# Attention scores of a tile issued on TensorE as two halves instead of one run, in a fused transformer kernel on eight cores

## The chip, the cores and the metric

The kernel runs on one Trainium2 chip, as the same program on all 8 cores, with different data on each. No core talks to another. The metric is device time in microseconds of the slowest core. One core has a matmul engine (TensorE, in the profile PE, with its weight loads apart as PEld), a vector engine (VectorE, DVE), a scalar engine (ScalarE, ACT), a general engine (GpSimd, POOL) and a queue engine that issues transfers (SyncE, SP). Each engine works through its own list of instructions in order and waits for the others by semaphores.

## The reference

The input is 2048 tokens of 128 numbers. Around one causal attention stand two stacks ("blocks") of six layers each. One layer is local attention with 16 heads of 64 numbers and windows of 32 tokens, and then a feed-forward part:

```python
def attn_layer(x, Wqkv, qs, ksc, Wo):
    q, k, v = heads_of(x @ Wqkv)             # 16 heads x 64
    q = l2norm(q) * qs;  k = l2norm(k) * ksc
    q, k = rotary(q), rotary(k)
    sim = einsum('bhwie,bhwje->bhwij', windows(q), window_and_the_one_before(k)) * 8
    attn = softmax(where(mask, -max, sim))   # 32 queries x 64 keys in each window
    return merge(einsum('bhwij,bhwje->bhwie', attn, v2)) @ Wo

def ffn_layer(x, g, bln, W1, b1, W2, b2):
    xn = layernorm(x) * g + bln
    a, gate = split(xn @ W1 + b1)
    return a * gelu(gate) @ W2 + b2

for i in range(6):
    x = attn_layer(shift_tokens(x), ...) + x
    x = ffn_layer(shift_tokens(x), ...) + x
```

The whole is `x + 0.5*stack(layernorm(x))`, then `+ attention(layernorm(x))`, then `+ 0.5*stack(layernorm(x))` again. Every core computes what its own last 256 tokens need.

## The kernel before

**Tiles and steps.** The first block treats each of its 6 layers as 16 tiles of 128 tokens, 96 tiles in all. They go through a software pipeline of six stages: in one step of the pipeline, `full_step(at)`, every engine works on up to six tiles, `at[0]` the youngest and `at[5]` the oldest. The tile of stage 2 is the one whose scores are computed. The order inside a step is written out by hand for each engine, as a list of `run(...)` calls. The second block computes only the last 4, later 3, tiles of each layer (21 tiles in all), in a longer hand-written order, `layer_step`. Between the blocks stand a normalisation and the causal attention.

**One step of TensorE in the first block** runs, in this order: projections and transposes for the tiles of stages 1 to 4, the statistics of the layer norm, `transpose_p` of stage 3 twice, `scores` of stage 2 (line 361), `spread` of stage 4 (line 438, a transpose that lays 1/deviation over the partitions), `project_qk(at[0], 0)` and `project_qk(at[0], 1)` (lines 333 to 335, three matmuls each), `ffn_gate` of stage 4 (line 443), `p_times_v` of stage 3 (line 399), `project_qk(at[0], 3)`, `ffn_up` (line 443 again), `project_out` (line 412), `ffn_down` (line 465) and `transpose_q(at[1], 0)`.

**The scores** of a tile are two mask products (line 369) and 64 small products (line 375), which the profile records as 128 matmuls with 128 weight loads. The loop's outermost index `j` goes over four groups of two head pairs. The heads of even and odd rank go into two PSUM banks, so each bank is complete only when the last group is done. `scores` waits for both halves of the transposed queries and keys (`qt_done[0..1]`, `kt_done[0..1]`, which ScalarE's `place_q` at line 602 and `place_k` at line 622 set), for the halo of the keys and for the two banks, and counts up `s_done` once, at its last product.

**Who needs the scores.** VectorE's `row_max(at[2], 0)` and `row_max(at[2], 1)` (line 883) wait for `s_done`. In VectorE's list `over_deviation(at[4])` (line 938) stands between these two. It needs `spread` and makes `fxn`, for which TensorE's `ffn_gate` waits. `project_qk(at[0], ...)` waits for `x_lo` (POOL line 1137), which follows on the rounding of x on DVE (line 853). `spread` waits for `ln_inv` (POOL line 1178). On ScalarE, `place_q`, `place_k` and `halo` of the next tile wait until the scores have been read.

**Weights.** For every layer whose successor needs them, six of the 16 steps also round a chunk of the next layer's weights on DVE (line 831) and split it on POOL (line 837). That is so in all six layers of the first block, 36 of 96 steps. On DVE the rounding stands ahead of the rounding of x.

Of the kernel before, what the change touches and what calls it, by code (L numbers as in the profile page):

```python
# [28 lines left out]
P = 128  # L29
TILE = 128  # L30
WINDOW = 32
DH = 64
PAIRS = 8
HALVES = 2
# [18 lines left out]
def bass_macaron(nc, x_t, keep, pad, real, w_qkv, w_o, w_1, w_2, vecs, qk_scales, trig, rebase, mask, ident, causal,  # L53
# [9 lines left out]
    with ctx:  # L63
# [101 lines left out]
        v_done, tq_done, tk_done = (  # L165
            [sem(f"{s}{i}") for i in range(2)] for s in ("v_done", "tq_done", "tk_done"))
        tp_done = [sem(f"tp_done{i}") for i in range(2)]
        s_done, pv_done = (sem(s) for s in ("s_done", "pv_done"))
        qk_done, = (
            [sem(f"{s}{i}") for i in range(4)] for s in ("qk_done",))  # L170
        wo_done, mean_done, var_done, spread_done = (
# [153 lines left out]
        def pe_block(pe, blk):  # L325
# [30 lines left out]
                transpose(bank, qk[:, 2 + h, :]).then_inc(tk_done[h], 1)  # L356


            def scores(b):
                if not b.first:  # L360
                    pe.wait_ge(halo_done, b.n - b.L + 1)
                for h in range(HALVES):
                    done(pe, qt_done[h], b)
                    done(pe, kt_done[h], b)
                out = [take_bank(pe, b.bank.s[i], (sub_done[i], b.n + 2)) for i in range(2)]
                which = 0 if b.first else 1 if b.t % 2 else 1 + b.t // 2
                for i in range(2):
                    rows = slice(DH * i, DH * (i + 1))
                    nc.tensor.matmul(out[i][:, :].rearrange("p (j k) -> p j k", k=P), spreadb[rows, :],
                                     maskb[rows, which, :].unsqueeze(1).broadcast_to([DH, PPH, P]),  # L370
                                     start=True, stop=False, skip_group_check=True)
                for j, u, wl, s, i in itertools.product(range(PPH), range(2), range(2), range(2), range(2)):
                    rows, pr, w = slice(DH * i, DH * (i + 1)), 2 * j + s, 2 * u + wl
                    place = WINDOW * (2 * wl + s)
                    last = nc.tensor.matmul(  # L375
                        out[i][place:place + WINDOW, j * P + u * 64:j * P + u * 64 + 64],
                        qT[rows, pr, WINDOW * w:WINDOW * (w + 1)], kT[rows, pr, WINDOW * w:WINDOW * w + 64],
                        start=False, stop=(j == PPH - 1 and u == 1), skip_group_check=True)
                last.then_inc(s_done, 1)

            def transpose_p(c, h):
                done(pe, pn_done[h], c)
# [86 lines left out]
            def full_step(at):  # L469
                run(at[1], project_qk, 2)  # L470
                run(at[2], transpose_k, 1)
                run(at[4], mean)
                run(at[3], project_v, 1)
                run(at[2], transpose_k, 0)
                run(at[3], project_v, 0)
                run(at[2], transpose_q, 1)
                run(at[4], variance)
                run(at[3], transpose_p, 1)
                run(at[3], transpose_p, 0)
                run(at[2], scores)  # L480
                run(at[4], spread)
                run(at[0], project_qk, 0)
                run(at[0], project_qk, 1)
                run(at[4], ffn_gate)
                run(at[3], p_times_v)
                run(at[0], project_qk, 3)
                run(at[4], ffn_up)
                run(at[3], project_out)
                run(at[4], ffn_down)
                run(at[1], transpose_q, 0)  # L490

            def layer_step(at):
                run(at[1][1], project_qk, 0)
                run(at[2][2], spread)
                run(at[1][1], project_qk, 2)
                run(at[1][1], project_qk, 1)
                run(at[1][0], transpose_q, 0)
                run(at[2][2], ffn_gate)
                run(at[2][3], p_times_v)
                run(at[2][2], ffn_up)  # L500
                run(at[1][1], project_qk, 3)
                run(at[1][0], transpose_q, 1)
                run(at[1][0], transpose_k, 0)
                run(at[2][3], project_out)
                run(at[1][0], transpose_k, 1)
                run(at[2][2], ffn_down)
                run(at[1][0], scores)
                run(at[2][3], mean)
                run(at[1][2], project_qk, 0)
                run(at[2][3], variance)  # L510
                run(at[1][0], project_v, 0)
                run(at[1][2], project_qk, 1)
                run(at[1][0], project_v, 1)
                run(at[2][3], spread)
                run(at[1][2], project_qk, 2)
                run(at[2][3], ffn_gate)
                run(at[2][3], ffn_up)
                run(at[1][1], transpose_k, 0)
                run(at[1][2], project_qk, 3)
                run(at[1][1], transpose_k, 1)  # L520
                run(at[1][1], transpose_q, 0)
                run(at[2][3], ffn_down)
                run(at[1][0], transpose_p, 0)
                run(at[1][1], transpose_q, 1)
                run(at[1][1], project_v, 1)
                run(at[1][1], project_v, 0)
                run(at[1][0], transpose_p, 1)
                run(at[1][1], scores)
                run(at[1][3], project_qk, 1)
                run(at[1][0], p_times_v)  # L530
                run(at[1][3], project_qk, 0)
                run(at[1][3], project_qk, 2)
                run(at[1][3], project_qk, 3)
                run(at[1][2], transpose_k, 0)
                run(at[1][0], project_out)
                run(at[1][2], transpose_q, 1)
                run(at[1][2], transpose_k, 1)
                run(at[1][2], transpose_q, 0)
                run(at[1][1], transpose_p, 1)
                run(at[1][2], project_v, 1)  # L540
                run(at[1][1], transpose_p, 0)
                run(at[1][2], scores)
                run(at[1][0], mean)
                run(at[1][1], p_times_v)
                run(at[1][0], variance)
                run(at[1][2], project_v, 0)
                run(at[1][0], spread)
                run(at[1][1], project_out)
                run(at[1][0], ffn_gate)
                run(at[1][3], transpose_k, 0)  # L550
                run(at[1][1], mean)
                run(at[1][0], ffn_up)
                run(at[1][3], transpose_q, 0)
                run(at[1][3], transpose_k, 1)
                run(at[1][3], transpose_q, 1)
                run(at[1][1], variance)
                run(at[1][0], ffn_down)
                run(at[1][2], transpose_p, 0)
                run(at[1][2], transpose_p, 1)
                run(at[1][1], spread)  # L560
                run(at[1][3], scores)
                run(at[0][0], project_qk, 0)
                run(at[0][0], project_qk, 1)
                run(at[1][1], ffn_gate)
                run(at[1][1], ffn_up)
                run(at[1][2], p_times_v)
                run(at[1][3], project_v, 1)
                run(at[1][1], ffn_down)
                run(at[0][0], project_qk, 2)
                run(at[0][0], project_qk, 3)  # L570
                run(at[1][2], project_out)
                run(at[1][3], project_v, 0)
                run(at[1][2], mean)
                run(at[1][3], transpose_p, 0)
                run(at[1][3], transpose_p, 1)
                run(at[1][2], variance)
# [11 lines left out]
        def act_block(act, blk):  # L588
# [9 lines left out]

            def place_q(b, h):
                done(act, tq_done[h], b)  # L600
                before(act, s_done, b)
                nc.scalar.activation(qT[:, h * PPH:(h + 1) * PPH, :],  # L602
                                     banks[b.bank.q[h]][:, :].rearrange("p (j t) -> p j t", t=TILE),
                                     ACT.Copy).then_inc(qt_done[h], 1)
# [1 line left out]
            def halo(b):  # L606
                if b.first:
                    return
                before(act, s_done, b)
                for h in range(HALVES):  # L610
                    before(act, kt_done[h], b)
                if b.n == 1:
                    act.wait_ge(ld_rest, REST_LOADS * 16)
# [2 lines left out]

            def place_k(b, h):
                done(act, tk_done[h], b)
                before(act, s_done, b)
                if not b.first:  # L620
                    act.wait_ge(halo_done, b.n - b.L + 1)
                nc.scalar.activation(kT[:, h * PPH:(h + 1) * PPH, WINDOW:],
# [217 lines left out]
        def dve_block(dve, blk):  # L840
# [37 lines left out]
                nc.vector.tensor_reduce(ssq[:, i, :], heads(sq[:, i % 2, :]), AX_X, ALU.add).then_inc(ssq_done[i], 1)  # L878

            def row_max(c, h):  # L880
                done(dve, s_done, c)
                before(dve, sub_done[h], c)
                nc.vector.tensor_reduce(mx[:, h, :], heads(banks[c.bank.s[h]][:, :]), AX_X, ALU.max)\  # L883
                    .then_inc(max_done[h], 1)
# [760 lines left out]
        def dve_causal(dve):  # L1645
# [19 lines left out]
            for i in range(FIRST_Q, TILES):  # L1665
# [14 lines left out]
                if r >= 1:  # L1680
# [6 lines left out]

        X_LOADS, MASK_LOADS, TABLE_LOADS, REST_LOADS = 3, 4, 1, 1

        PE_SEMS = [*qk_done, *v_done, *tq_done, *tk_done, s_done, *tp_done, pv_done, wo_done, mean_done,  # L1690
                   var_done, spread_done, gate_done, up_done, down_done, n_mean, n_var, n_spread, c_proj, c_s,
                   c_t, c_o, c_ot]
        ACT_SEMS = [halo_done, log_done, guess_done, *sq_done, *qt_done, *kt_done, *exp_done, *vt_done, *pt_done, ot_done, fsq_done,
# [211 lines left out]
```

## Time and profile before

| what | value |
|---|---|
| time, median of 3 runs | 2204.91 us (2202.18 to 2213.4) |
| span of the profiled execution, slowest core (core 5) | 2199.0 us |
| spans of all cores in it | 2173.9 to 2199.0 us |
| PE busy in the span | 2008.7 us, 91% |
| DVE / POOL / ACT busy | 1816.4 / 1727.6 / 1680.0 us (83% / 79% / 76%) |
| DMA queue share | q1 16.5%, instruction queues 0.8% and 0.2% of 16 engines |
| tiles through `scores` | 96 in the first block, 21 in the second |

The profile shows one execution; its own time is known as its span, 2199.0 us, which lies 5.9 us under the median of the timed runs. Busy time of an engine is the time in which it has an instruction under way. The bracket at the end of a line of the timeline is the time that the engine stood idle just before it, with who released it. "issue" there means that nothing which the profile shows was being waited for. Line numbers are those of the kernel before. The first block fills the span from about 56 to 1620 us.

### The profile page before, as it was taken

The page shows a single profiled execution, that of the slowest core. Times are in us where ns is not written, and L with a number is a line of the kernel's source. Part 1 is how long each engine was busy: PE and PEld are TensorE (multiplying, and loading weights), DVE is VectorE, ACT ScalarE, POOL GpSimd, SP SyncE. Part 2 cuts the span into 40 slices and gives each one's busy share as a digit, 9 for nine tenths or more (in the row PEclk, how much of TensorE's full clock was granted, in tenths as well). Part 3 has the DMA queues.
Part 4 walks back from the last instruction along what each step waited for, and adds up shares of the span by engine and source line. Part 5 has one row for each costly group of instructions (what it writes and reads, how often), then busy time and mean ns, then how long its engine had stood idle before and what let it go on. Part 6 is the DMA issues. An engine that isn't in the chain of part 4 may idle for free. (4 is left out here: it accounts for less than half of the span.)

```text
span 2199.0 us, 88365 instructions; the slowest of 8 cores (2173.9 to 2199.0 us)
## 1 busy us (share of the span) xinstructions
PE 2008.7 (91%) x32725; PEld 1708.4 (78%) x32725; DVE 1816.4 (83%) x4311; ACT 1680.0 (76%) x3203; POOL 1727.6 (79%) x2187
## 2 busy tenths in 40 slices
PE   4899999999999999999999999999987878998887
PEld 3688888888888888888888788888874567776676
DVE  6799989889989889998999899899943478877765
ACT  1688888888888888888888889888862356776665
POOL 4898888888889888898889888898840188888664
PEclk7999999999999999999999999999996889999999
DMA  5112112121121211212111211112110011112111
GB/s 157 33 44 69 44 41 65 39 67 44 43 61 40 75 40 40 65 41 70 46 50 51 72 43 48 54 43 71 38 40 15 0 50 54 50 58 75 38 42 30
DMA packets 68921, 112.52 MB, mean 51 GB/s; under 512 B 9898, under 2 KB 39218, under 8 KB 66835
## 3 DMA queue, kind: packets, MB, share of 16 engines
q1 hardware_dynamic: 68500, 106.86, 16.5%
q8 instruction: 269, 4.41, 0.8%
q14 instruction: 152, 1.25, 0.2%
HBM read 46.93 MB, written 0.13 MB: 21 GB/s over the span
## 5 line engine op out<-in xcount | busy, mean ns | idle before, releaser
L1145 POOL TENSOR_TENSOR qk<-raw,scratch 128x512 f32<-128x512 f32 x468 | 589.9, 1279 | 24.9 <-DVE scratch L869 12.3
L1184 POOL TENSOR_TENSOR qk<-qk,inv 128x512 f32<-128x512 f32 x468 | 475.6, 1046 | 1.5 <-POOL inv L1172 1.0
L596 ACT ACTIVATE scratch<-bank 128x512 f32<-128x512 f32 x468 | 280.2, 600 | 154.5 <-PE bank L335 129.5
L869 DVE TENSOR_TENSOR scratch<-bank,tab 128x256 f32<-128x256 f32 x936 | 343.1, 412 | 66.1 <-POOL qk L1145 53.6
L333 PE MATMUL bank<-w_hi,x_hi 128*128 128x512 f32 x702 | 338.5, 482 | 31.1 <-POOL x_lo L1137 17.9
L1190 POOL TENSOR_TENSOR scratch<-scratch,rinv 128x512 f32<-128x512 f32 x234 | 240.0, 1045 | 107.1 <-DVE rinv L900 107.1
L859 DVE TENSOR_TENSOR raw<-bank,tab 128x512 f32<-128x512 f32 x468 | 317.0, 679 | 6.3 <-issue 4.2
L878 DVE TENSOR_REDUCE sums<-scratch 128x8 f32<-128x512 f32 x468 | 314.6, 676 | 3.7 <-ACT scratch L596 3.6
L345 PE MATMUL bank<-identf,qk 128*128 128x128 f32 x1872 | 283.4, 277 | 24.1 <-POOL qk L1184 16.8
L585 ACT ACT_TABLE_LOAD x224 | 287.4, 1283 | 6.4 <-issue 2.3
L654 ACT ACTIVATE pT<-bank 64x512 f32<-64x512 f32 x468 | 278.2, 594 | 16.6 <-PE bank L345 11.1
L345 PEld LDWEIGHTS bank<-identf,qk 128*128 128x128 f32 x1872 | 224.7, 142 | 84.2 <-POOL qk L1184 36.0
L334 PE MATMUL bank<-w_lo,x_hi 128*128 128x512 f32 x702 | 288.0, 410 | 1.0 <-issue 1.0
L335 PE MATMUL bank<-w_hi,x_lo 128*128 128x512 f32 x702 | 287.7, 410 | 0.2 <-issue 0.2
L399 PE MATMUL bank<-pT,v_area 128*64 128x64 f32 x7488 | 250.2, 226 | 4.6 <-issue 4.5
L399 PEld LDWEIGHTS bank<-pT,v_area 128*64 128x64 f32 x7488 | 233.2, 140 | 25.4 <-issue 24.9
L412 PE MATMUL bank<-oT,wo 128*128 128x128 f32 x1872 | 231.3, 277 | 3.5 <-ACT oT L665 3.5
L412 PEld LDWEIGHTS bank<-oT,wo 128*128 128x128 f32 x1872 | 220.5, 193 | 7.5 <-ACT oT L665 4.1
L883 DVE TENSOR_REDUCE mx<-bank 128x8 f32<-128x512 f32 x234 | 159.1, 685 | 74.9 <-PE bank L375 74.5
L602 ACT ACTIVATE qT<-bank 128x512 f32<-128x512 f32 x234 | 144.4, 620 | 91.3 <-PE bank L345 91.3
L375 PE MATMUL bank<-kT,qT 64*32 64x64 f32 x14976 | 179.6, 227 | 37.0 <-issue 37.0
L443 PEld LDWEIGHTS bank<-fxn,w 128*128 128x128 f32 (+1 forms) x1404 | 189.2, 186 | 28.1 <-DVE fxn L938 6.0
(121 smaller groups left out, 3838.9 us busy)
## 6 DMA issues: line engine op xcount, KB each, us to landing
v_area<-v_area SPq DMA_DIRECT2D x234, 192.0 KB, 2.5
wraw<-w_qkv_dram SPq DMA_DIRECT2D x12, 1536.0 KB, 6.9
v_area<-v_area SPq DMA_DIRECT2D x105, 128.0 KB, 2.4
trig_sb<-trig_dram SPq DMA_DIRECT2D x96, 128.0 KB, 2.4
wo<-w_o_dram SPq DMA_DIRECT2D x12, 512.0 KB, 4.7
w<-w_dram SPq DMA_DIRECT2D x12, 341.0 KB
w<-w_dram SPq DMA_DIRECT2D x12, 128.0 KB
xm<-x_t_dram SPq DMA_DIRECT2D x1, 1024.0 KB, 4.8
```

Source lines behind the costliest of these rows:

```text
L333: nc.tensor.matmul(out[:, :], hi, w_part(w_hi, a.L, k), start=True, stop=False)
L334: nc.tensor.matmul(out[:, :], hi, w_part(w_lo, a.L, k), start=False, stop=False)
L335: return nc.tensor.matmul(out[:, :], lo, w_part(w_hi, a.L, k), start=False, stop=True)
L345: last = nc.tensor.transpose(bank[:, j * P:(j + 1) * P], src[:, j * P:(j + 1) * P], identf[:, :])
L399: last = nc.tensor.matmul(banks[d.bank.o[wl]][64 * i:64 * i + 64, pr * 64:(pr + 1) * 64], src[:, pr // PPH, first_col:first_col + DH], pT[ ...
L412: last = nc.tensor.matmul(bank[:, 0:TILE], wo[:, d.L % 2, pr, :], oT[:, pr, :], start=(pr == 0), stop=(pr == PAIRS - 1))
L585: nc.scalar.preload_act_table_set(name)
L859: nc.vector.tensor_tensor(heads(cosp[:, i, :]), heads(banks[a.bank.qk[i]][:, :]), over_heads(tab[:, i // 2 * 2, :]), ALU.mult).then_inc(co ...
L869: last = nc.vector.tensor_tensor(heads(sinp[:, i, :])[:, :, o * half:(o + 1) * half], heads(banks[a.bank.qk[i]][:, :])[:, :, (1 - o) * hal ...
L878: nc.vector.tensor_reduce(ssq[:, i, :], heads(sq[:, i % 2, :]), AX_X, ALU.add).then_inc(ssq_done[i], 1)
L1145: nc.gpsimd.tensor_tensor(qk[:, i, :], cosp[:, i, :], sinp[:, i, :], ALU.add).then_inc(rope_done[i], 1)
L1184: nc.gpsimd.tensor_tensor(heads(qk[:, i, :]), heads(qk[:, i, :]), per_head(rnorm[:, i, :]), ALU.mult).then_inc(norm_done[i], 1)
```

## The change

`scores(b)` becomes `scores(b, h)`. Half 0 takes the waits for the halo and the two banks, and for `qt_done[0]` and `kt_done[0]`, issues the two mask products, and then the products of the first four head pairs. Half 1 waits for `qt_done[1]` and `kt_done[1]` and issues the products of the last four. Each half counts up its own semaphore. Everything that waited for `s_done` now waits for the half that it concerns, or for both (`row_max`, `halo`). In the first block `spread(at[4])` and `project_qk(at[0], 0)` stand between the halves; in the second block the halves follow one another at all four places. No other engine's order changes.

```diff
-            def scores(b):
-                if not b.first:
-                    pe.wait_ge(halo_done, b.n - b.L + 1)
-                for h in range(HALVES):
-                    done(pe, qt_done[h], b)
-                    done(pe, kt_done[h], b)
-                out = [take_bank(pe, b.bank.s[i], (sub_done[i], b.n + 2)) for i in range(2)]
+            def scores(b, h):
+                out = [banks[b.bank.s[i]] for i in range(2)]
+                if h == 0:
+                    if not b.first:
+                        pe.wait_ge(halo_done, b.n - b.L + 1)
+                    for i in range(2):
+                        take_bank(pe, b.bank.s[i], (sub_done[i], b.n + 2))
+                done(pe, qt_done[h], b)
+                done(pe, kt_done[h], b)
+                if h == 0:
+                    ...
-                for j, u, wl, s, i in itertools.product(range(PPH), range(2), range(2), range(2), range(2)):
+                half = range(h * PPH // HALVES, (h + 1) * PPH // HALVES)
+                for j, u, wl, s, i in itertools.product(half, range(2), range(2), range(2), range(2)):
...
-                last.then_inc(s_done, 1)
+                last.then_inc(s_done[h], 1)
...
-                run(at[2], scores)
+                run(at[2], scores, 0)
                 run(at[4], spread)
                 run(at[0], project_qk, 0)
+                run(at[2], scores, 1)
                 run(at[0], project_qk, 1)
...
             def place_q(b, h):
                 done(act, tq_done[h], b)
-                before(act, s_done, b)
+                before(act, s_done[h], b)
...
             def row_max(c, h):
-                done(dve, s_done, c)
+                for half in range(HALVES):
+                    done(dve, s_done[half], c)
```

## Rows read from the trace of the kernel before

**Rows 1.** Page, part 1: busy time, share of span and instructions.

```profile
PE 2008.7 (91%) x32725; PEld 1708.4 (78%) x32725; DVE 1816.4 (83%) x4311; ACT 1680.0 (76%) x3203; POOL 1727.6 (79%) x2187
```

**Rows 2.** Windows: stretch, length, busy (count) PE PEld DVE ACT POOL, clock, DMA.

```profile
55.79:1603.30 1547.51, 1481.05 (x25800) 1290.45 (x25800) 1400.04 (x3322) 1323.98 (x2517) 1355.27 (x1726) 0.99 0.18 51
1047.81:1063.40 15.59, 15.44 (x276) 13.61 (x276) 14.65 (x36) 14.24 (x28) 13.95 (x19) 1.00 0.16 46
434.97:451.58 16.61, 15.90 (x277) 13.64 (x277) 15.57 (x37) 14.18 (x28) 15.29 (x20) 1.00 0.15 42
284.91:302.60 17.69, 15.55 (x276) 13.68 (x277) 14.53 (x36) 14.19 (x28) 13.74 (x19) 1.00 0.14 40
1013.18:1032.12 18.94, 16.93 (x275) 14.93 (x276) 14.61 (x36) 14.29 (x28) 13.72 (x19) 0.91 0.13 37
```

**Rows 3.** Timeline, one step: start, duration, engine, line, operation, count, [idle, releaser].

```profile
1046.85 0.65 ACT L602 ACTIVATE qT<-bank 128x512 f32<-128x512 f32 x1
...
1047.81 0.39 PE L369 MATMUL bank<-maskb,spreadb 64*128 64x512 bf16 x2
1048.02 0.57 POOL L1178 TENSOR_TENSOR ln_inv<-ln_var,minus_half 128x1 f32<-128x1 f32 x1
...
1048.13 1.48 PE L375 MATMUL bank<-kT,qT 64*32 64x64 f32 x128
1048.56 0.46 POOL L1137 TENSOR_TENSOR x_lo<-xA,x_hi 128x128 fp32r<-128x128 f32 x1
...
1049.54 0.32 PE L438 MATMUL bank<-identf,ln_inv 128*128 128x128 f32 x1
...
1049.62 0.47 PE L333 MATMUL bank<-w_hi,x_hi 128*128 128x512 f32 x1
1049.65 0.69 DVE L883 TENSOR_REDUCE mx<-bank 128x8 f32<-128x512 f32 x1 [0.31 <-PE bank L375]
...
1050.26 0.34 DVE L938 SCALAR_TENSOR_TENSOR fxn<-fxc,vec,bank 128x128 f32<-128x128 f32 x1
1050.40 0.40 PE L333 MATMUL bank<-w_hi,x_hi 128*128 128x512 f32 x1
...
1051.10 0.82 PE L443 MATMUL bank<-fxn,w 128*128 128x128 f32 x6
```

**Rows 4.** Timeline of a step in which DVE and POOL prepare weights.

```profile
434.38 0.66 PE L345 MATMUL bank<-identf,scratch 128*128 128x128 f32 x4 [0.35 <-POOL scratch L1190]
...
435.29 1.48 PE L375 MATMUL bank<-kT,qT 64*32 64x64 f32 x128
435.52 0.76 POOL L1178 TENSOR_TENSOR ln_inv<-ln_var,minus_half 128x1 f32<-128x1 f32 x1
...
436.24 0.46 POOL L1137 TENSOR_TENSOR x_lo<-xA,x_hi 128x128 fp32r<-128x128 f32 x1
...
438.27 0.82 PE L443 MATMUL bank<-fxn,w 128*128 128x128 f32 x6
...
442.59 0.76 DVE L869 TENSOR_TENSOR scratch<-bank,tab 128x256 f32<-128x256 f32 x2 [0.92 <-POOL qk L1145]
...
444.76 0.93 PE L465 MATMUL bank<-hid,w 128*128 128x128 f32 x6 [0.31 <-DVE hid L949]
```

**Rows 5.** Waits, first block: engine, line, releaser, us in total, times, longest.

```profile
PE bank L375 <- issue: 29.3, 17, 3.0
...
PE bank L333 <- issue: 3.4, 2, 1.8
...
PE bank L438 <- issue: 1.9, 1, 1.9
```

**Rows 6.** Page, part 3: queue that fetches instructions, packets, MB, share.

```profile
q8 instruction: 269, 4.41, 0.8%
```

**Rows 7.** Windows from the end of one "issue" wait to the next.

```profile
107.93:174.81 66.88, 63.26 (x1094) 54.55 (x1094) 61.70 (x144) 56.84 (x108) 61.11 (x77) 1.00 0.15 42
1016.91:1081.68 64.77, 63.23 (x1093) 55.74 (x1094) 57.87 (x139) 56.85 (x108) 54.98 (x70) 0.97 0.15 43
```

More of the change, by code:

```diff
@@ L167, in bass_macaron @@
         tp_done = [sem(f"tp_done{i}") for i in range(2)]
-        s_done, pv_done = (sem(s) for s in ("s_done", "pv_done"))
+        s_done = [sem(f"s_done{h}") for h in range(2)]
+        pv_done = sem("pv_done")
         qk_done, = (
@@ L356, in transpose_k @@
                 transpose(bank, qk[:, 2 + h, :]).then_inc(tk_done[h], 1)
-            def scores(b):
-                if not b.first:
-                    pe.wait_ge(halo_done, b.n - b.L + 1)
-                for h in range(HALVES):
-                    done(pe, qt_done[h], b)
-                    done(pe, kt_done[h], b)
-                out = [take_bank(pe, b.bank.s[i], (sub_done[i], b.n + 2)) for i in range(2)]
[L366 to L371, printed above, removed]
-                for j, u, wl, s, i in itertools.product(range(PPH), range(2), range(2), range(2), range(2)):
+            def scores(b, h):
[8 more added lines that the diff above has]
+                if h == 0:
+                    which = 0 if b.first else 1 if b.t % 2 else 1 + b.t // 2
+                    for i in range(2):
+                        rows = slice(DH * i, DH * (i + 1))
+                        nc.tensor.matmul(out[i][:, :].rearrange("p (j k) -> p j k", k=P), spreadb[rows, :],
+                                         maskb[rows, which, :].unsqueeze(1).broadcast_to([DH, PPH, P]),
+                                         start=True, stop=False, skip_group_check=True)
+                half = range(h * PPH // HALVES, (h + 1) * PPH // HALVES)
+                for j, u, wl, s, i in itertools.product(half, range(2), range(2), range(2), range(2)):
                     rows, pr, w = slice(DH * i, DH * (i + 1)), 2 * j + s, 2 * u + wl
@@ L506, in layer_step @@
                 run(at[2][2], ffn_down)
-                run(at[1][0], scores)
+                run(at[1][0], scores, 0)
+                run(at[1][0], scores, 1)
                 run(at[2][3], mean)
@@ L527, in layer_step @@
                 run(at[1][0], transpose_p, 1)
-                run(at[1][1], scores)
+                run(at[1][1], scores, 0)
+                run(at[1][1], scores, 1)
                 run(at[1][3], project_qk, 1)
@@ L541, in layer_step @@
                 run(at[1][1], transpose_p, 0)
-                run(at[1][2], scores)
+                run(at[1][2], scores, 0)
+                run(at[1][2], scores, 1)
                 run(at[1][0], mean)
@@ L560, in layer_step @@
                 run(at[1][1], spread)
-                run(at[1][3], scores)
+                run(at[1][3], scores, 0)
+                run(at[1][3], scores, 1)
                 run(at[0][0], project_qk, 0)
@@ L608, in halo @@
                     return
-                before(act, s_done, b)
                 for h in range(HALVES):
+                    before(act, s_done[h], b)
                     before(act, kt_done[h], b)
@@ L618, in place_k @@
                 done(act, tk_done[h], b)
-                before(act, s_done, b)
+                before(act, s_done[h], b)
                 if not b.first:
@@ L1688, in bass_macaron @@
         X_LOADS, MASK_LOADS, TABLE_LOADS, REST_LOADS = 3, 4, 1, 1
-        PE_SEMS = [*qk_done, *v_done, *tq_done, *tk_done, s_done, *tp_done, pv_done, wo_done, mean_done,
+        PE_SEMS = [*qk_done, *v_done, *tq_done, *tk_done, *s_done, *tp_done, pv_done, wo_done, mean_done,
                    var_done, spread_done, gate_done, up_done, down_done, n_mean, n_var, n_spread, c_proj, c_s,
```

## Prediction, written before the changed kernel was run

> **What bounds the kernel now.** I read the busy shares first [rows 1]: PE leads with 91% of the span, DVE has 83%, the others less. A share over the whole span is a mean over unlike stages, so I went on to the windows of the first block [rows 2]: there PE is busy for 1481 of 1547.5 us, 96%. A single step of its pipeline has one of three forms. Most take about 15.6 us, 15.44 of them with PE busy: here PE is the bound and every idle moment added to it is paid. The 36 steps that prepare weights take about 16.6 us; in the one shown PE has 0.7 us to spare, and DVE (15.57 busy) and POOL (15.29) are nearly as full as PE (15.90). The third form is a step of either kind that is longer for no reason in the program: 17.7 us, or 18.9 us with the clock at 0.91.
>
> The waits say what that third form is [rows 5]. PE stands idle 20 times in or right behind the scores, 34.6 us in all (29.3 + 3.4 + 1.9), up to 3.0 us at a time, for nothing that the profile shows. I asked what these places have in common. Between two of them lie 1094 matmuls and 1094 loads, elsewhere 1093 and 1094 [rows 7]. The queue that fetches instructions moved 4.41 MB in 269 packets, 16.4 KB each [rows 6]; PE's 32725 matmuls and as many loads [rows 1] make 243 recorded instructions to a packet, if this queue is PE's. 2188 / 243 is 9.0, and 2187 / 243 too: the waits stand whole packets apart. So I take them for waits of PE for its next packet of instructions. The scores bring 128 matmuls and 128 loads, a whole packet, in 1.41 us (1048.13 to 1049.54 [rows 3]), while the mean is 2.2 packets in a step of 15.6 us.
>
> The Trainium skill, page "Runtime: NRT & Kernel Launch", section "Instruction fetch mechanics", says that instructions come in blocks of 16 KiB, that the next is fetched while the current one runs, and that the cost of crossing a boundary is mostly hidden. The packet's size agrees with rows 6; that it is hidden does not hold where 20 waits take 34.6 us [rows 5]. By the page's rule splitting the scores would relieve nothing; that is a rival below.
>
> **The change in an ordinary step of the first block** (60 of 96). Removed: the first half waits no longer for the second half of the queries. Worth nothing: `place_q` ends at 1047.50 and the mask product starts at 1047.81 only, behind the transposes of PE itself [rows 3]. Moved: `spread`, `project_qk(at[0], 0)` stand 0.70 us earlier (half of 1.41), the second half of the scores stands behind them. Worked through with rows 3:
>
> The first half ends at 1048.84. `ln_inv` is ready at 1048.59, so `spread` runs at once. `x_lo` is ready at 1048.56 + 0.46 = 1049.02, so the projection starts at about 1049.06 instead of 1048.92: a new wait of 0.14. It takes 0.78 (1049.62 to 1050.40). The turn from full matmuls to small products costs 0 to 0.16 by the rows (two masks to the first product take 0.32 with no gap; at most a whole matmul's length beyond its pitch, 0.48 against 0.32); I take 0.10. The second half then runs from 1049.94 to 1050.64.
>
> Now the wait that this makes. `row_max` needs both halves. It starts 0.11 after the scores' end (1049.65 against 1049.54), and `over_deviation`, which TensorE's `ffn_gate` needs, is queued behind it on DVE: it starts 0.61 later and takes 0.34. With 0.06 for the signal (an estimate from the 0.04 to 0.11 seen in these rows) the gate can start 1.12 after the scores' end. Before, 1.56 of PE's own work lay between (1049.54 to 1051.10) and hid that. Now only the second projection is left, 0.70 (1050.40 to 1051.10): PE waits 0.42 for `fxn`, and `p_times_v`, a projection, `ffn_up`, `project_out` and `ffn_down` are queued behind it. Sum: 0.14 + 0.10 + 0.42 = 0.66 us per step. DVE itself begins `row_max` 1.1 later, but has 0.9 idle in the step (14.65 of 15.59 [rows 2]) and gains PE's own 0.66, so it should not fall behind. 60 x 0.66 = 40 us.
>
> **In a step with weights** (36 of 96) [rows 4] the rounding of x comes later. The first half ends at 436.00, `x_lo` is ready at 436.70, so the projection starts at 436.74 instead of 436.09: 0.65. The rest is as above: gate at 436.74 + 0.78 + 0.10 + 0.70 + 0.11 + 0.61 + 0.34 + 0.06 = 439.44 instead of 438.27, 1.17 later. PE has slack here, 0.31 before `ffn_down` and 0.35 before `transpose_p`, and DVE gets 0.92 back where it waits for POOL. What remains is 1.17 - 0.66 = 0.51, if POOL keeps its pace; the bounds are 0 (a loop of POOL sets the step and PE fits into it) and 1.17 (all shift together). 36 x 0.51 = 18 us. Together 58 us; with the bounds (0.3 and 0.8 in ordinary steps) 18 to 90.
>
> **What the split gives back.** Between the halves now lie at least 0.08 + 0.78 + 0.10 us and the wait of 0.14 or more: a packet's worth of instructions around the scores lasts about 1.1 us longer, so a fetch has that much more time. The 20 waits average 1.73 us. I count 1.0 off each: 20 us of 34.6. A step with a wait of about 2 us is 2.1 longer where the clock stays (17.69 against 15.59) and 3.35 longer where it is at 0.91 [rows 2], so the shorter waits may also spare clock. The mean clock of the block is 0.99, so at most 15 us hang on it, and I count 5. Bounds: 0, and all the waits with the clock that follows them, less what weight steps hide anyway, 38. I take 25.
>
> **Elsewhere.** In the second block the halves are adjacent: nothing lies between, the later waits can only let PE start sooner, some tenths of a us at 21 tiles; I count 0, bounds -2 and +2. One semaphore more rides on a product. SP and POOL are passed by nothing.
>
> Sum: +58 - 25 = +33. The profiled execution would go from 2199 to 2232; the runs lie some us above their span, so I apply it to the median: 2205 + 33 = **2238 us**, 1.5% slower.
>
> **Rivals.** (a) *The relief is nil.* If the waits depend on how many packets are crossed and not on how fast, the fetches cost what they did: +58, 2263 us. This is also what the page's rule above gives. Against it: 20 waits in the shortest part of the step cannot be chance. Chance 0.15.
> (b) *Faster: relief larger than the new wait.* The waits for instructions vanish with the clock losses behind them, 38 us, and `fxn` comes in time, so that only 0.14 + 0.10 of a step remain, and in the weight steps nothing: 60 x 0.24 = 14. That gives -24, 2181 us. It decides where the new waits come to less than 38 / 96 = 0.4 us a step. For it: 1.0 to 1.1 us more spacing is over half of a mean wait. Against it: the chain `row_max` to `over_deviation` to gate has all its lengths in rows 3, and PE has nothing else in its list. Chance 0.13.
> (c) *Cancelled:* half the penalty (POOL's loop sets the weight steps, 40 at most in the others, part of it hidden) against 25 to 35 of relief: within 11 us of before, about 2210. Chance 0.20.
> (d) *Much slower:* the new idle moments in every step lower the clock more often. At 1.3 us each (3.35 - 2.05) in one step of four, 24 steps, that is 31 on top: 2269 us. Chance 0.07. My forecast itself has 0.45.
>
> The range takes in (a), (c) and most of the forecast's bounds and leaves the far end of (b) and (d): 2198 to 2268. About 0.5% (11 us) is what a measurement of this kernel can tell from no change. Faster by more: (b), 0.13. Within: (c), 0.20. Slower by more: forecast, (a) and (d), 0.67.
>
> **What would show it.** In the trace after: a wait of about 0.4 us of PE at the gate (line 443) for `fxn` in most steps of the first block; waits of the first projection for `x_lo`, about 0.1, and 0.6 in weight steps; ordinary steps of about 16.2 us; waits for `row_max` on DVE a us longer; "issue" waits in the scores fewer and down to below 1 us on average, and gone from the first half. Ordinary steps that stay at 15.6 would refute the main term; "issue" waits as long as before, the relief. If the total of the new waits is below 38 us, (b) or (c) comes true.

## The result and the profile after

The changed kernel takes 2225.53 us (median of 11 runs) against 2204.91 us. The ratio of the two is 1.0087, with a 95% interval of 1.0057 to 1.0116: slower by 0.9%, where 1.5% was forecast (2238 us). (In some runs of either kernel the cores of one die ran at a lower clock; the ratio leaves those runs out.)

The page of the changed kernel, part 1, and two groups of its part 5 (line, engine, operation, output and input, count, then busy time with the mean of one, then idle time before them with its main releaser). Lines have moved by 1 to 11: 375 is now 380, 438 is 443, 443 is 448, 883 is 894, 938 is 949.

```profile
PE 2044.8 (92%) x32725; PEld 1691.3 (76%) x32725; DVE 1794.3 (81%) x4311; ACT 1685.1 (76%) x3203; POOL 1727.7 (78%) x2187
...
L894 DVE TENSOR_REDUCE mx<-bank 128x8 f32<-128x512 f32 x234 | 159.7, 687 | 183.8 <-issue 175.2
...
L448 PE MATMUL bank<-fxn,w 128*128 128x128 f32 (+1 forms) x1404 | 208.0, 287 | 24.8 <-DVE fxn L949 21.1
```

Before, the first of these groups read:

```profile
L883 DVE TENSOR_REDUCE mx<-bank 128x8 f32<-128x512 f32 x234 | 159.1, 685 | 74.9 <-PE bank L375 74.5
```

The work is the same, 32725 matmuls, and VectorE's busy time has not grown [rows 1]. What has grown is idle time: VectorE stands 184 us ahead of `row_max` where it stood 75, and TensorE 25 us ahead of the gate, 21 of them for `fxn`, where it stood 6.5.

One ordinary step, one with weights and one with a wait for instructions, in the windows of the changed kernel (columns as in rows 2):

```profile
1063.76:1080.15 16.39, 16.06 (x281) 13.56 (x275) 14.51 (x36) 14.16 (x28) 13.80 (x19) 1.00 0.15 42
1180.49:1197.07 16.58, 16.18 (x282) 13.57 (x276) 14.86 (x37) 14.21 (x28) 15.25 (x20) 1.00 0.16 42
1280.96:1298.36 17.40, 16.35 (x281) 13.64 (x276) 14.59 (x36) 14.27 (x28) 13.89 (x19) 1.00 0.15 41
```

Against rows 2, the ordinary step has grown from 15.59 to 16.39, the weight step not at all (16.61 to 16.58), and the step with a wait for instructions takes 17.40, where rows 2 had 17.69 and, with the clock at 0.91, 18.94.

The timeline of that ordinary step, to be laid beside rows 3:

```profile
1062.97 0.86 PE L380 MATMUL bank<-kT,qT 64*32 64x64 f32 x64
1063.44 0.46 POOL L1148 TENSOR_TENSOR x_lo<-xA,x_hi 128x128 fp32r<-128x128 f32 x1
...
1063.76 0.32 PE L443 MATMUL bank<-identf,ln_inv 128*128 128x128 f32 x1
...
1063.99 0.48 PE L334 MATMUL bank<-w_hi,x_hi 128*128 128x512 f32 x1
...
1064.87 0.86 PE L380 MATMUL bank<-kT,qT 64*32 64x64 f32 x64
...
1065.65 0.50 PE L334 MATMUL bank<-w_hi,x_hi 128*128 128x512 f32 x1
1065.82 0.69 DVE L894 TENSOR_REDUCE mx<-bank 128x8 f32<-128x512 f32 x1 [1.61 <-issue]
...
1066.42 0.34 DVE L949 SCALAR_TENSOR_TENSOR fxn<-fxc,vec,bank 128x128 f32<-128x128 f32 x1
...
1066.82 0.38 PE L448 MATMUL bank<-fxn,w 128*128 128x128 f32 x1 [0.20 <-DVE fxn L949]
```

From the first product of the scores to the first of the gate it takes 3.85 us (1062.97 to 1066.82) against 2.97 (1048.13 to 1051.10 [rows 3]). The 0.88 come in pieces. The projection waits for `x_lo` (0.23 behind `spread` instead of 0.08): 0.15. The two bursts of scores take 0.79 and 0.78 instead of 1.41: 0.16. The first projection and the turn back to small products take 0.88 instead of 0.78: 0.10. The second projection and the gate's wait take 1.17 instead of 0.70: the three matmuls of a projection that follows on small products take 0.80 (see the timeline of e3 below), so 0.10 are a turn and 0.37 are the wait for `fxn`. The idle time that the profile prints, 0.20, is smaller, as it counts from the modelled end of the matmul before. `row_max` stands at 1065.82, right behind the scores' end, after 1.61 us of idleness, `over_deviation` behind it, and the gate 0.06 behind that.

The waits of TensorE in the first block of the changed kernel (columns as in rows 5):

```profile
PE bank L448 <- DVE fxn L949: 17.4, 84, 0.3
PE bank L380 <- issue: 11.2, 18, 1.0
```

In rows 5 the waits for instructions had 29.3 + 3.4 + 1.9 us; now 11.2 are left and none is above 1.0 us. On all eight cores, the waits over 0.25 us in the scores all stand in the second half, none in the first.

For all comparisons below I counted the same stretches in the trace of every profiled execution, as means over its eight cores: the span, the first block (from the first to the 96th `spread`), the second block (from the 97th `spread` to the end), the "issue" waits of TensorE over 0.25 us in the first block, and the median of ordinary and of weight steps without such a wait and at full clock. us throughout. Each row is one execution, and not all come from the same chip: before, e4 and e8, which should be alike, differ by 2.6 us in span, so less than that says nothing.

| kernel | span | first block | second block | issue waits | ordinary step | weight step |
|---|---|---|---|---|---|---|
| before | 2186.3 | 1549.6 | 382.5 | 34.0 | 15.67 | 16.55 |
| changed | 2213.2 | 1582.2 | 377.6 | 9.5 | 16.47 | 16.64 |
| e1 adjacent | 2175.4 | 1545.6 | 374.3 | 31.5 | 15.68 | 16.47 |
| e2 spread between | 2176.1 | 1547.5 | 375.9 | 17.9 | 15.79 | 16.60 |
| e3 fxn first | 2175.6 | 1546.5 | 375.5 | 5.6 | 16.02 | 16.60 |
| e4 before, fxn first | 2188.9 | 1551.6 | 382.4 | 34.7 | 15.64 | 16.52 |
| e5 two projections | 2218.0 | 1587.0 | 376.0 | 1.1 | 16.68 | 16.84 |
| e6 before, shifted | 2191.8 | 1548.0 | 383.9 | 31.1 | 15.63 | 16.52 |
| e7 half the products | 2138.6 | 1515.6 | 369.3 | 0.2 | 15.55 | 16.60 |
| e8 adjacent, all waits | 2186.7 | 1549.1 | 379.9 | 31.6 | 15.67 | 16.55 |
| e9 spread, fxn first | 2179.9 | 1546.9 | 376.8 | 19.1 | 15.79 | 16.59 |
| e10 early half | 2214.2 | 1582.4 | 375.5 | 19.5 | 16.49 | 16.60 |
| e11 small split | 2159.2 | 1533.7 | 375.3 | 34.8 | 15.66 | 15.87 |

The typical core has lost 27 us (2186.3 to 2213.2), more than the metric shows, which is set by the slowest: the span of core 5, slowest before with 2199.0, went to 2215.9 only. It had had 36.5 us of "issue" waits, the most but one of the eight.

### The profile page after: what moved, and what is told of

The parts are those of the page before. It is cut to its first block and busy times, and to the rows that moved or that the text cites. A ratio compares the mean times of both kernels' runs of the same rounds, so it can differ in the third digit from the quotient of the medians.

```text
span 2217.9 us, 88470 instructions; the slowest of 8 cores (2207.3 to 2217.9 us)
## 1 busy us (share of the span) xinstructions
PE 2044.8 (92%) x32725; PEld 1691.3 (76%) x32725; DVE 1794.3 (81%) x4311; ACT 1685.1 (76%) x3203; POOL 1727.7 (78%) x2187
## 5 line engine op out<-in xcount | busy, mean ns | idle before, releaser
L879 DVE TENSOR_TENSOR scratch<-bank,tab 128x256 f32<-128x256 f32 x936 | 336.3, 411 | 16.7 <-ACT scratch L606 6.1
L346 PE MATMUL bank<-identf,qk 128*128 128x128 f32 x1872 | 279.5, 274 | 22.1 <-POOL qk L1195 16.6
L448 PEld LDWEIGHTS bank<-fxn,w 128*128 128x128 f32 (+1 forms) x1404 | 178.0, 183 | 76.8 <-DVE fxn L949 61.6
L448 PE MATMUL bank<-fxn,w 128*128 128x128 f32 (+1 forms) x1404 | 208.0, 287 | 24.8 <-DVE fxn L949 21.1
L380 PEld LDWEIGHTS bank<-kT,qT 64*32 64x32 f32 x14976 | 163.9, 105 | 80.5 <-issue 80.2
```

Of the source, the lines that this page charges most:

```text
L346: last = nc.tensor.transpose(bank[:, j * P:(j + 1) * P], src[:, j * P:(j + 1) * P], identf[:, :])
L448: last = nc.tensor.matmul(bank[0:n, k * TILE:(k + 1) * TILE], w1[:, f.L % 2, first_col + off:first_col + off + n], fxn[:, :], start=True, ...
L879: last = nc.vector.tensor_tensor(heads(sinp[:, i, :])[:, :, o * half:(o + 1) * half], heads(banks[a.bank.qk[i]][:, :])[:, :, (1 - o) * hal ...
```

## Experiments

**e1, the halves adjacent.** The change without anything between the halves.

```diff
                 run(at[2], scores, 0)
+                run(at[2], scores, 1)
                 run(at[4], spread)
                 run(at[0], project_qk, 0)
-                run(at[2], scores, 1)
                 run(at[0], project_qk, 1)
```

> The changed kernel with its two halves adjacent in the first block too (first half, second half, spread, projection 0, projection 1). Theory A (the cost of 0.8 us in an ordinary step comes from what stands between the halves and behind them: the wait for fxn, the wait for x_lo, the turns between small and full matmuls; the gain comes from the spacing of the scores): ordinary steps back at 15.7 us, waits on issue in the first block back at 30 to 37 us a core, the second block as in the changed kernel (about 5 us shorter than before), so about 2200 us, ratio 0.995 to 1.00. Rival B (the split itself costs, by its extra semaphore and its waits): ordinary steps stay above 16.2, about 2220 us.

2188.66 us, ratio to before 0.9956 (0.9925 to 0.9987). Ordinary steps are back at 15.68 and the waits for instructions at 31.5 us. The split costs nothing by itself; the whole loss lies in what stands between. The second block is 8 us shorter than before, more than expected; e8 takes that up.

**e2, only `spread` between the halves**, both projections behind the second.

> The changed kernel with only spread between the halves; both projections follow the second half. Theory A: no wait for fxn at the gate (1.4 us of projections lie behind the scores again) and none for x_lo, so an ordinary step costs only the turns, 15.9 us; the burst is only 0.2 us longer, so the waits on issue stay at 25 us or more a core. About 2205 to 2212 us. Rival C (the relief comes from the split into two bursts, whatever lies between): waits on issue near 8 us, about 2190 us.

2185.67 us, ratio 0.9945 (0.9925 to 0.9965), better than expected. The ordinary step costs 0.12 more than before, and the waits for instructions fall by half for a gap of about a quarter of a us. Theory A had expected 25 us or more to stay, rival C about 8; it is 17.9. How much is between the bursts matters, but even little of it helps. In the waits of its first block (columns as in rows 5):

```profile
PE bank L380 <- issue: 15.8, 12, 2.0
```

**e3, `fxn` first.** TensorE's order is that of the changed kernel.

```diff
-                run(at[2], row_max, 0)
                 run(at[4], over_deviation)
+                run(at[2], row_max, 0)
                 run(at[2], row_max, 1)
```

> The changed kernel with over_deviation ahead of row_max 0 in the list of VectorE in the first block; TensorE's order is that of the changed kernel. Theory A: the wait at the gate (0.37 us in a step) goes, ordinary steps 16.1 us instead of 16.47, weight steps as they are, waits on issue still about 8 us: 60 x 0.37 = 22 us less, 2203 us, about as before. Rival D (row_max itself is late and VectorE sets the step): no gain, 2222 us, with VectorE's idle time gone.

2183.39 us, ratio 0.9950 (0.9931 to 0.9970). This one swap on VectorE turns the loss into a gain: 36 us less in the first block than the changed kernel, where 22 were expected. The ordinary steps make 27 of them (60 x 0.45), the waits for instructions, which fall from 9.5 to 5.6, another 4; the rest I have not taken apart. In its timeline `fxn` is ready 2 us ahead of the gate, and the gate follows on the second projection without a wait:

```profile
1040.64 0.34 DVE L949 SCALAR_TENSOR_TENSOR fxn<-fxc,vec,bank 128x128 f32<-128x128 f32 x1
...
1042.16 0.50 PE L334 MATMUL bank<-w_hi,x_hi 128*128 128x512 f32 x1
1042.32 1.29 DVE L894 TENSOR_REDUCE mx<-bank 128x8 f32<-128x512 f32 x2 [1.34 <-PE bank L380]
...
1042.96 0.82 PE L448 MATMUL bank<-fxn,w 128*128 128x128 f32 x6
```

`row_max` is as late here, after 1.34 us of idleness, and it costs nothing: rival D falls. The ordinary step shrinks by 0.45, a little more than the 0.37 of the wait. What is left over before, 0.35, are the turns and `x_lo`.

**e4, the same swap in the kernel before.**

> The kernel before with the same swap on VectorE alone. Theory A: there the gate did not wait for fxn (1.56 us of other work covered 1.12), so nothing changes: ratio 0.998 to 1.002, ordinary steps 15.7 us. Rival E (the swap is good by itself, since it frees VectorE or the gate earlier): ratio below 0.995.

Ratio 0.9992 (0.9971 to 1.0013): nothing, as 1.56 us of other work covered the chain there [rows 3].

**e5, both projections between the halves, `fxn` first.**

> VectorE's order of e3_fxn_first, and both projections between the halves (first half, spread, projection 0, projection 1, second half). Theory A: the pair of projections is no longer parted, which saves a turn of 0.1 us against e3_fxn_first, and the packets get 0.7 us more; row_max comes 0.7 us later, into VectorE's idle time. Ordinary steps 15.9 us, waits on issue under 5 us, ratio to before 0.990 to 0.994. Rival J (VectorE has no 0.7 us left, since row_max and less_max hold back the sines behind them and with them hidden, for which ffn_down waits): ordinary steps over 16.1 us and waits of PE for hid, ratio over 0.996.

2231.13 us, ratio 1.0134 (1.0114 to 1.0154). The waits for instructions are all but gone, 1.1 us, and the kernel is the slowest of all. One ordinary step of it, a long one (the median is 16.68):

```profile
1080.76:1097.59 16.83, 16.37 (x281) 13.75 (x276) 14.67 (x37) 14.45 (x28) 14.08 (x19) 1.00 0.15 44
```

In the timeline of that step, from `ffn_up` on:

```profile
1087.20 0.82 PE L448 MATMUL bank<-fxn,w 128*128 128x128 f32 x6
1087.28 1.41 DVE L879 TENSOR_TENSOR scratch<-bank,tab 128x256 f32<-128x256 f32 x4
...
1088.17 2.02 PE L417 MATMUL bank<-oT,wo 128*128 128x128 f32 x16
...
1089.20 0.86 DVE L960 SCALAR_TENSOR_TENSOR hid<-bank,bias,gate 128x128 f32<-128x128 f32 x3
...
1090.11 0.94 PE L470 MATMUL bank<-hid,w 128*128 128x128 f32 x6
```

Rival J holds, by the path that it named and by one beside it. `project_out` writes a bank that the sines (line 879), which stand behind `row_max` on VectorE, still read: it starts 0.97 us behind `ffn_up` (1087.20 to 1088.17; 0.97 is the median too, 0.66 in e3). And `ffn_down` starts 0.05 behind the end of `hid` (1090.06); in 97% of the steps it starts within 0.1 us of it, in e3 in 1%. So there is slack for `row_max` to come 1.1 us late, and not 0.7 to 0.8 more, about 1.9.

**e6, the packets shifted.** The kernel before, with 64 instructions at the head of TensorE's first block:

```diff
+            filler = sem("filler")
+            for _ in range(64):
+                pe.sem_inc(filler, 1)
```

> The kernel before, with 64 semaphore increments that nobody waits for at the head of TensorE's first block, a quarter of a packet of instructions if a packet holds 256. Nothing else is moved. Theory F (the waits on issue in the scores are waits for the next packet of instructions): the boundaries between packets fall 64 instructions earlier in the program, so the waits appear in other steps than before (none at the ordinals of matmul at which they stood, within 10), again about 9 packets apart, and their sum in the first block is 25 to 45 us. Rival G (they belong to fixed places of the program: a transfer, the mask, a bank): the same steps wait as before, as long as before.

The profiled execution took 2200.62 us, the kernel before 2200.63 (median) on the same chip. Counted as ordinals of matmul and over all cores, the waits over 0.6 us stood at 27 places before and stand at 28 places here; no place lies within 10 matmuls of an old one, the nearest is 30 away. Their sum is about the same (31.1 against 34.0 us). In the stretch shown, from one to the next, it is again nine packets (windows, columns as in rows 2):

```profile
215.97:279.40 63.43, 61.09 (x1095) 53.85 (x1095) 56.69 (x137) 56.10 (x107) 55.57 (x73) 1.00 0.17 44
```

Nothing but the position in the instruction stream was moved, and the waits moved with it. A count over all recorded instructions of TensorE, the semaphore ones too, gives the size of a packet: 68997 on a core in the kernel before, in 269 packets, which is 256 to a packet (the 243 of the prediction counted matmuls and loads alone). Divide the number of instructions ahead of a wait by 256, and the remainder is 187 to 189 at each of the 165 waits over 0.6 us before, and at each of the 163 here. So it is in every run that has such waits; the stretches between two waits are nine packets, or seven, or two. That settles what they are: TensorE waiting for its next packet.

**e7, half the products of the scores left out** (`range(1)` for `s`).

> The kernel before with only half of the scores' products (those of even pair index; the other 32 of 64 are left out, so half of the scores are the mask alone). Theory F: the burst is 64 matmuls with 64 loads, half a packet, so a whole packet lasts over 2 us everywhere; the waits on issue fall from 34 us to 10 or less, though the burst is only twice as short. Ordinary steps shorten by at most the 0.70 us of products left out: 15.0 us. Rival G (the burst is not what starves PE): the waits go down with the number of packets only, by a tenth, to about 30 us.

One run of 2155.66 us. The waits for instructions fall from 34.0 to 0.2 us, while the packets only fall from 269 to 211, so it is the burst that makes the waits, not the number of packets:

```profile
q8 instruction: 211, 3.46, 0.7%
...
1005.37 1.10 PE L375 MATMUL bank<-kT,qT 64*32 64x64 f32 x64
1006.39 0.32 PE L438 MATMUL bank<-identf,ln_inv 128*128 128x128 f32 x1
```

The 64 products that are left take 1.02 us (1005.37 to 1006.39) where 128 took 1.41, so TensorE has 0.39 us less to do, and not the 0.70 expected. The ordinary step falls by 0.12 only, to 15.55, and TensorE waits for `hid` instead: `ffn_down` starts within 0.1 us of its end in 97% of the steps, before in 41%. An ordinary step in the windows (columns as in rows 2):

```profile
1006.39:1021.93 15.54, 15.37 (x218) 13.30 (x212) 14.54 (x36) 14.18 (x28) 13.90 (x19) 1.00 0.17 46
```

The longest waits of its first block (columns as in rows 5):

```profile
PE bank L465 <- DVE hid L949: 13.0, 46, 0.6
PE bank L345 <- POOL scratch L1190: 12.3, 36, 0.3
```

So there is a second bound right under the first: the loop through the other engines takes 15.55. The first block is 34 us shorter, of which 60 x 0.12 = 7 are the steps themselves: all the waits for instructions and the clock lost behind them cost about 27 us a core (an estimate from these medians).

**e8, adjacent, with all waits ahead of the first half**, as before the change.

> The kernel e1_adjacent, but the first half waits for the queries and keys of both halves, as before the change; only the two semaphores are left of the split. Theory H (the second block's gain of 5 to 8 us a core comes from the first half starting before place_q and place_k of the second): the second block goes back to 382 us, ratio to before 0.999 to 1.001, and to e1_adjacent 1.003. Rival I (it comes from other places of the packet boundaries, as the number of TensorE's instructions has changed): the second block stays near 375 us unless the number of instructions goes back too; then the waits on issue there say which.

Ratio to before 0.9984 (0.9969 to 1.0000). The second block goes from 374.3 to 379.9, before 382.5. Over two thirds of its gain come from the first half not waiting for the second half's queries and keys, 5.6 us. The waits of the scores in the second block of the kernel before (columns as in rows 5):

```profile
PE bank L375 <- issue: 7.8, 4, 2.2
...
PE bank L369 <- ACT qT L602: 1.1, 3, 0.4
```

The same waits in e1:

```profile
PE bank L380 <- issue: 3.8, 4, 1.6
...
PE bank L373 <- ACT qT L612: 0.5, 3, 0.2
```

The wait for the queries itself was only 1.1 us. With it go other things: from e8 to e1 the waits for instructions in the second block fall from 11.9 to 9.5 us on the mean of cores, and the time lost to a lower granted clock (the block's length times one less that clock) from 17.4 to 13.0. Which of these brings the other is open. Before, the two stood at 12.4 and 18.9, close to e8; what makes the 2.6 us between those two is open as well.

**e9, `spread` between and `fxn` first.**

> e2_spread_between with over_deviation ahead of row_max 0 on VectorE. Theory A: e2 showed 2.2 us of waits for fxn in the block and 10 us of turns; the first goes. Ordinary steps 15.75 us, waits on issue about 18 us, ratio to before 0.993 to 0.994. Rival (the swap does nothing where the gate has cover): ratio as e2_spread_between, 0.9945.

Ratio 0.9955 (0.9934 to 0.9977), no different from e2: the rival holds, the swap does nothing where the gate has cover.

**e10, the first half ahead of the second `transpose_p`**, `fxn` first:

```diff
                 run(at[3], transpose_p, 1)
+                run(at[2], scores, 0)
                 run(at[3], transpose_p, 0)
-                run(at[2], scores, 0)
                 run(at[4], spread)
                 run(at[2], scores, 1)
```

> As e9_spread_fxn_first, but the first half of the scores stands ahead of the second transpose_p, so that a transpose of 0.54 us and spread lie between the halves and the second half ends where it ended before. Theory A: the packets get 0.8 us more, waits on issue 8 to 14 us, the gate has its cover; new costs are a wait of 0.25 us for place_q, whose bank the scores take over, and one more turn. Ordinary steps 15.9 to 16.0 us, ratio 0.992 to 0.996. Rival K (the bank's wait is longer, since place_q 1 stands late in ScalarE's list): ordinary steps over 16.1 us, ratio over 0.998.

Ratio 1.0121 (1.0082 to 1.0160). Rival K holds. The longest of the waits of its first block:

```profile
PE bank L373 <- ACT qT L612: 48.1, 82, 0.7
```

Here it shows that in the first block the first half has never been freed from `place_q` of the second: the scores' second bank is the one that holds those transposed queries (`s=[3, 0]`, `q=[1, 0]`), so `take_bank` waits for what the diff drops. At its place in the changed kernel that wait is covered. The waits for instructions missed their forecast too: 19.5 us, no fewer than with `spread` alone (17.9 and 19.1), where 8 to 14 were expected. Half a microsecond of transposes between the halves brought nothing, 0.8 of a projection did; why is open.

**e11, POOL's split of the weights cut to 16 of 512 columns** from layer 2 on, in the kernel before.

> The kernel before, in which POOL splits only 16 of 512 columns of a weight chunk for layer 2 and after, so the weights' low parts are wrong there and all else is done. The product of the other engines stays: VectorE still rounds whole chunks. Theory L (POOL sets the pace of the weight steps, which is why they hid the new waits): weight steps of the first block fall from 16.55 us to 15.7 to 16.0, and the wait of PE for POOL ahead of transpose_p goes. Rival M (VectorE's rounding of weights ahead of x sets them): they stay above 16.4 us.

One run of 2174.55 us. Weight steps fall from 16.55 to 15.87, the waits ahead of `transpose_p` for POOL from 10.6 to 2.2 us; VectorE still rounds whole chunks. POOL sets these steps. One of them:

```profile
925.69:941.57 15.88, 15.75 (x281) 13.69 (x277) 14.91 (x37) 14.18 (x28) 14.27 (x20) 1.00 0.16 44
```

## Why the prediction came out as it did

The sign, the range and the main mechanism held; three terms of the sum were mis-sized, and one bound was wrong. The errors went in opposite directions: against the forecast the ordinary steps cost 8 us more and the weight steps 15 less, the relief was 7 smaller, and the second block gained 5. So 33 stood where the mean of cores moved by 27, and it is in part luck that the sum came out so near.

- *The gate's wait for `fxn`* was forecast at 0.42 us per ordinary step and is 0.37 in the timeline; e3 removes it and gets 0.45 a step back. The wait for `x_lo`: 0.14 forecast, 0.15 measured.
- *The turns between full and small matmuls* failed as the step put them: 0.10 in all, where they take 0.16 + 0.10 + 0.10 = 0.36. I had looked for one turn; there are four (into and out of each burst), two more than before, and the second projection, which used to follow on the first, has become one more start behind a burst. The ordinary step was forecast to grow by 0.66 and grew by 0.80 (0.88 in the pieces, part of which the rest of the step takes up).
- *The weight steps* were forecast at +0.51 and came out at +0.09, near the lower bound that I had named and not taken (the wait for `x_lo` was put at 0.65 there; the projection starts 0.4 later behind `spread` than before). I let all of the delay beyond TensorE's visible slack through. e11 shows that POOL sets these steps; TensorE's delay must first exceed POOL's loop, and it did not. Together the penalty is 60 x 0.80 + 36 x 0.09 = 51 us where 58 stood.
- *What the split gives back*: the first block grew by 32.6 us on the mean of cores, so 51 - 33 = 18 us came back, where 25 stood. The waits shrank by more than forecast, from 34.0 to 9.5, 24 us and not 20; those left are 0.6 us on average and all in the second half, as forecast. The clock term, 5 us, was about right: the time lost to it in the first block (its length times one less the granted clock, mean of cores) went from 9.6 to 2.9 us, and at the prediction's price, 1.3 us for a step that loses 1.7 by this measure (0.09 x 18.94), that is 5. What was too high is what the waits cost. 10 of the 24 us stood in weight steps, and there they bought nothing: the mean of all 36, waits included, was 16.71 before and is 16.72 after. Where a weight step without a wait stands right behind a step with one, it took 15.6 on average before, later ones 16.6, which fits POOL, the engine that sets these steps, catching up during the wait. On core 5, which set the time before, the first block grew by 26 us only (1556.4 to 1582.2), which is why the metric moved by 19 to 21 and not by 27.
- *The second block* was put at 0, bounds -2 and +2; it gained 4.9 us, outside these bounds. I had only looked at the wait's own length.
- *"Every idle moment added to PE is paid"* is too simple: e7 shows the loop of the other engines at 15.55, 0.1 under TensorE's.

Of the rivals, (a), no relief, falls with the result (34.0 to 9.5 us of waits) and with e1 and e7. The Trainium skill, page "Runtime: NRT & Kernel Launch", section "Instruction fetch mechanics", says that the cost of crossing a block boundary is mostly hidden; here it is not, where 256 instructions run in 1.41 us. Its other statement, that instructions come block by block, is what e6 shows. (b) named the right condition: with the new wait below 0.4 us a step the sign turns. e3 is that case, 0.35 a step, and it is faster by 0.5%; in its first block, though, loss and relief only cancel (1546.5 against 1549.6), and most of the gain is the second block's.

## What to carry to other kernels

Before parting a run of instructions, ask what waits for its end, and what is queued behind that waiter on its engine: here the waiter, `row_max`, had a microsecond of slack, but the instruction behind it had not, and swapping the two was worth 36 us. Idle time of an engine that "waited for nothing" is worth a count of all recorded instructions ahead of its places: if they stand whole packets apart, a few instructions of long duration inside the burst can relieve it. Here a quarter of a microsecond halved it, though the transposes of e10 added nothing to that. In steps set by another engine the same delay costs nearly nothing, so cost each kind of step by itself.

## What the runs showed of the hardware

- TensorE waits for its next packet of instructions (16.4 KB, 256 instructions by the count in e6) where 128 matmuls and 128 loads run in 1.41 us, 1 to 3 us at a time; with 64 and 64 in 1.02 us, half of the products left out, it does not (0.2 us a core in e7).
- What is left of the 34 us of waits goes with what lies between two such half bursts: nothing 31.5, `spread` 17.9 or 19.1, `spread` and four transposes 19.5, `spread` and one projection 9.5, or 5.6 with `fxn` first, `spread` and two projections 1.1.
- Here a turn between full matmuls and products of 64 by 32 costs about 0.1 us (0.79 for a half burst in place of 0.70, 0.80 for a projection in place of 0.70).
